# A PSUM bank table, one semaphore for each product, and a new common order in the second phase

## The diff under test

Each product of the second phase has a bank of its own choosing from a table, `BANK_OF`, which gives any bank to any stage. The wait for a free bank is worked out from that table for each sequence, with the lead of the step and the first and last sequence of a kind of product taken into account. Each kind of product has its own semaphore for full. `ORDER` is a new list; steps in it may be marked `-`, which puts them a pass later (here `ptr:3`, `att:3` and `onorm:3`). The transposes at the end of layer 1 (`y0`, `y1`) have bank uses of their own; before, they took the banks of `wd0` and `wd1`, and the output projection waited for their copies. The instructions of each step and their shapes stay as they are.

```diff
@@ class Banks
-    def wait_free(self, eng, done, name):
-
-        signal, k = self.before[name]
-        if not (isinstance(done, int) and done == 0 and k < 0):
-            eng.wait_ge(signal.sem, signal.at(done, k))
-
-    def wait_full(self, eng, done, name):
-
-        bank, k = self.where[name]
-        eng.wait_ge(self.full[bank], done * self.count[bank] + k + 1)
+    def happens(self, use, s):
+        return self.since.get(use[0], 0) <= s < self.count
+
+    def wait_free(self, eng, s, name):
+
+        n = self.at[name]
+        _, bank, lead, *_ = self.uses[n]
+        for back, held in ((0, self.uses[:n]), (-1, self.uses), (-2, self.uses)):
+            found = [use for use in held if use[1] == bank and self.happens(use, s - lead + back + use[2])]
+            if found:
+                name, _, before, _, _, released, k = found[-1]
+                eng.wait_ge(released.sem, released.at(s - lead + back + before - self.since.get(name, 0), k))
+                break
+
+    def wait_full(self, eng, s, name):
+
+        _, _, _, full, k, _, _ = self.uses[self.at[name]]
+        eng.wait_ge(full.sem, full.at(s - self.since.get(name, 0), k))
...
 ORDER = """
-exp:0 hxload:0 score:0.0 mask:0.0 mask:0.1 wo:0 score:0.1 add:0 hxs:0 wo:1 add:1 mask:1.0 score:1.0 x1load:0 rate:0
-psq:0 pq:0 mean:0 cen:0 resload:0 pk:0 pss:0 pt:0.0 rx:0 mask:1.1 score:1.1 rt:0 pnorm:0 pt:0.1 mask:2.0 prate:0
-score:2.0 sq:0 rtc:0 exp:1 att:0 outstore:0 prot:0 vc:0 v:0 rx:1 score:2.1 padd:0 pt:1.0 sqs:0 ptr:0 onorm:0 ptc:0
-var:0 dev:0 mask:2.1 pt:1.1 pq:1 xn:0 pk:1 psq:1 pt:1.2 score:3.0 pss:1 rate:1 pt:1.3 prate:1 store:0 v:1 exp:2 hn:0
-vc:1 pnorm:1 pt:2.0 mask:3.0 att:1 prot:1 score:3.1 padd:1 hns:0 ptr:1 rx:2 ptc:1 onorm:1 rt:1 rtc:1 mask:3.1 pss:2
-rate:2 pq:2 psq:2 pk:2 pt:2.1 prate:2 pnorm:2 pt:2.2 ga:0 exp:3 rtc:2 pt:2.3 rt:2 prot:2 padd:2 vc:2 rate:3 rx:3
-onorm:2 ptc:2 v:2 gated:0 pss:3 gated:1 gelu:0 att:2 pt:3.0 psq:3 gelu:1 prate:3 ptr:2 pt:3.1 pq:3 pk:3 gelu:2 pnorm:3
-gated:2 ga:1 gelu:3 gated:3 vc:3 ga:2 pt:3.2 gated:4 gated:5 v:3 gelu:4 ga:3 ga:4 ga:5 fin:0 prot:3 wd:0 wd:1 gelu:5
-padd:3 sum:0 fin:1 sum:1 pt:3.3 rt:3 ptr:3 turnc:0 turnc:1 turn:0 ptc:3 onorm:3 turn:1 att:3 rtc:3
+ptr-:3 att-:3 onorm-:3 score:0.0 mask:0.0 score:0.1 mask:0.1 score:1.0 add:0 wo:0 rx:0 hxs:0 exp:0 wo:1 mask:1.0 pq:0
+psq:0 pk:0 pt:0.0 score:1.1 rt:0 rate:0 add:1 pss:0 mask:1.1 pnorm:0 pt:0.1 mean:0 cen:0 mask:2.0 prate:0 score:2.0
+prot:0 v:0 rtc:0 sqs:0 score:2.1 att:0 exp:1 sq:0 vc:0 padd:0 pt:1.0 dev:0 mask:2.1 pk:1 psq:1 var:0 ptr:0 ptc:0
+hxload:0 rate:1 prate:1 pq:1 pt:1.1 x1load:0 rx:1 pss:1 pt:1.2 score:3.0 pt:1.3 xn:0 pk:2 v:1 pnorm:1 onorm:0
+score:3.1 mask:3.0 prot:1 store:0 exp:2 padd:1 rtc:1 pt:2.0 pt:2.1 rate:2 mask:3.1 rt:1 vc:1 hns:0 vc:2 v:2 rx:2 hn:0
+ptc:1 pt:2.2 pss:2 onorm:1 gated:0 ptr:1 psq:2 gelu:0 pq:2 att:1 prate:2 rt:2 exp:3 pnorm:2 pt:2.3 ga:0 prot:2 padd:2
+ga:1 onorm:2 rtc:2 gated:1 gated:2 resload:0 rate:3 gated:3 gated:4 ga:2 att:2 gelu:1 rx:3 pk:3 pt:3.0 outstore:0 ga:3
+ptr:2 gelu:2 gated:5 ga:4 gelu:3 ptc:2 gelu:4 ga:5 pq:3 gelu:5 pt:3.1 pss:3 pnorm:3 psq:3 wd:0 prate:3 fin:0 wd:1
+sum:0 prot:3 fin:1 pt:3.2 sum:1 vc:3 padd:3 v:3 pt:3.3 rt:3 turnc:0 turnc:1 rtc:3 turn:0 turn:1 ptc:3
 """
+BANK_OF = """
+s0_0_0:7 s0_0_1:0 wo0:4 s0_1_0:1 s0_1_1:5 wo1:6 s1_0_0:2 s1_0_1:3 q0:4 mean:5 k0:2 pt0_0:0 s1_1_0:3 s1_1_1:7 r0:1
+pt0_1:0 s2_0_0:6 s2_0_1:7 o0:3 v0:4 s2_1_0:0 s2_1_1:1 pt1_0:5 q_t0:6 k_t0:5 var:4 pt1_1:7 q1:0 k1:2 pt1_2:1 s3_0_0:4
+s3_0_1:5 pt1_3:7 v1:0 pt2_0:3 o1:1 s3_1_0:1 s3_1_1:7 q_t1:3 k_t1:0 r1:2 q2:4 k2:6 pt2_1:4 pt2_2:2 g0:3 a0:2 pt2_3:5
+r2:7 v2:5 o2:5 pt3_0:4 q_t2:0 k_t2:2 pt3_1:1 q3:5 k3:6 g1:3 a1:2 g2:0 a2:1 pt3_2:6 v3:5 g3:7 a3:4 g4:5 a4:3 g5:0 wd0:4
+wd1:7 pt3_3:1 r3:2 q_t3:4 k_t3:3 y0:5 y1:7 o3:6
+"""
...
@@ pipeline
-            one_pass(-1, 1, (1,), {1: 0})
-            one_pass(0, 0, (1, 2), {1: 0})
-            passes(1, BATCH - 1, {1: 0, 3: 0})
-            one_pass(BATCH - 1, 1, (1, 2, 3), {1: 1, 3: 0})
-            one_pass(BATCH, 0, (1, 2, 3), {1: 1, 3: 0})
-            passes(BATCH + 1, SEQS - 1, {1: 1, 3: 1})
-            one_pass(SEQS - 1, 1, (2, 3), {3: 1})
-            one_pass(SEQS, 0, (3,), {3: 1})
+            for i in range(-1, SEQS + 1):
+                for name, lead, *at in SCHEDULE:
+                    s = i + lead
+                    layer = s // BATCH
+                    if name in steps and 0 <= s < SEQS and name not in (LAST_LAYER, FIRST_LAYER)[layer]:
+                        steps[name](s, s % 2, layer, *at)
...
@@ project_out
-                if m == 0 and layer == DEPTH - 1:
-                    pe.wait_ge(tokens_done.sem, tokens_done.at(s - BATCH))
```

More of the change, by code:

```diff
@@ L73, with __init__ @@
 class Banks:
[L77 to L88, removed]
-    def tile(self, name):
-        return self.tiles[self.where[name][0]]
-    def wait_free(self, eng, done, name):
-        signal, k = self.before[name]
-        if not (isinstance(done, int) and done == 0 and k < 0):
-            eng.wait_ge(signal.sem, signal.at(done, k))
-    def wait_full(self, eng, done, name):
-        bank, k = self.where[name]
-        eng.wait_ge(self.full[bank], done * self.count[bank] + k + 1)
+    def __init__(self, tiles, uses, count, since):
+        self.tiles, self.uses, self.count, self.since = tiles, uses, count, since
+        self.at = {use[0]: n for n, use in enumerate(uses)}
+    def tile(self, name):
+        return self.tiles[self.uses[self.at[name]][1]]
+    def happens(self, use, s):
[12 more added lines that the diff above has]
+        eng.wait_ge(full.sem, full.at(s - self.since.get(name, 0), k))
     def filled(self, instruction, name):
-        instruction.then_inc(self.full[self.where[name][0]], 1)
+        instruction.then_inc(self.uses[self.at[name]][3].sem, 1)
 def host_constants():
@@ L852 @@
          3: "wo add mean cen sq sqs var dev xn hn hns ga gelu gated wd fin store sum turn turnc x1load outstore"}
-STAGE = {step: stage for stage, steps in STEPS.items() for step in steps.split()}
+LEAD = {1: 1, 2: 0, 3: -1}
+LEAD_OF = {step: LEAD[stage] for stage, steps in STEPS.items() for step in steps.split()}
 FIRST_LAYER, LAST_LAYER = ("store",), ("sum", "turn", "turnc", "x1load", "outstore")
-LEAD = {1: 1, 2: 0, 3: -1}
 ORDER = """
-exp:0 hxload:0 score:0.0 mask:0.0 mask:0.1 wo:0 score:0.1 add:0 hxs:0 wo:1 add:1 mask:1.0 score:1.0 x1load:0 rate:0
@@ L863 @@
-onorm:2 ptc:2 v:2 gated:0 pss:3 gated:1 gelu:0 att:2 pt:3.0 psq:3 gelu:1 prate:3 ptr:2 pt:3.1 pq:3 pk:3 gelu:2 pnorm:3
-gated:2 ga:1 gelu:3 gated:3 vc:3 ga:2 pt:3.2 gated:4 gated:5 v:3 gelu:4 ga:3 ga:4 ga:5 fin:0 prot:3 wd:0 wd:1 gelu:5
-padd:3 sum:0 fin:1 sum:1 pt:3.3 rt:3 ptr:3 turnc:0 turnc:1 turn:0 ptc:3 onorm:3 turn:1 att:3 rtc:3
-"""
-SCHEDULE = steps_of(ORDER)
+ptr-:3 att-:3 onorm-:3 score:0.0 mask:0.0 score:0.1 mask:0.1 score:1.0 add:0 wo:0 rx:0 hxs:0 exp:0 wo:1 mask:1.0 pq:0
+psq:0 pk:0 pt:0.0 score:1.1 rt:0 rate:0 add:1 pss:0 mask:1.1 pnorm:0 pt:0.1 mean:0 cen:0 mask:2.0 prate:0 score:2.0
@@ L870, in stack_pass, with stack_steps @@
+r2:7 v2:5 o2:5 pt3_0:4 q_t2:0 k_t2:2 pt3_1:1 q3:5 k3:6 g1:3 a1:2 g2:0 a2:1 pt3_2:6 v3:5 g3:7 a3:4 g4:5 a4:3 g5:0 wd0:4
+wd1:7 pt3_3:1 r3:2 q_t3:4 k_t3:3 y0:5 y1:7 o3:6
+"""
+def stack_steps(order):
+    for word, *at in steps_of(order):
+        name = word.strip("+-")
+        yield (name, LEAD_OF[name] + word.count("+") - word.count("-"), *at)
+SCHEDULE = list(stack_steps(ORDER))
+BANK = {name: int(bank) for name, bank in (use.split(":") for use in BANK_OF.split())}
 def stack_pass(nc, inp, mod, x1_dram, stack_dram, parts_dram, out):
@@ L889, in stack_pass @@
         banks_all = [ctx.enter_context(nc.psum_tensor(f"b_bank{i}", [P, 512], F32)) for i in range(8)]
-        s_banks = banks_all[4:6]
         squares = sb("squares", [P, 4, P])
@@ L1013, in stack_pass @@
         stored = signal("stored", 1, 16)
+        q_full, k_full = signal("q_full", TILES), signal("k_full", TILES)
+        q_t_full, k_t_full = signal("q_t_full", TILES), signal("k_t_full", TILES)
+        v_full = signal("v_full", TILES)
+        s_full = [signal(f"s_full{i}", 2 * TILES) for i in range(2)]
+        pt_full = signal("pt_full", len(turn_uses))
+        r_full, o_full = signal("r_full", TILES), signal("o_full", TILES)
+        wo_full = signal("wo_full", CHUNKS)
+        mean_full, var_full = signal("mean_full", 1), signal("var_full", 1)
+        g_full, a_full = signal("g_full", HID_CHUNKS), signal("a_full", HID // P)
+        wd_full = signal("wd_full", CHUNKS)
+        turned = signal("turned", 2)
         x1_loaded = signal("x1_loaded", CHUNKS, 16)
         y_done = signal("y_done", CHUNKS)
-        turned = [signal(f"turned{i}", 1) for i in range(2)]
         tokens_done = signal("tokens_done", 2)
@@ L1029, in probs_t_until, with use @@
             return (sum(1 for x in on_act if x[0] <= w), sum(1 for x in on_dve if x[0] <= w))
[L1034 to L1042, removed]
+        uses = []
```

(88 more changed lines are left out.)

## The program it belongs to

```python
def _layer(x, wqkv, qs, ksc, wo, lg, lb, w1, b1, w2, b2):
    h = shift_token(x)
    q, k, v = jnp.split(h @ wqkv, 3, axis=-1)          # 8 heads of 64
    q = l2norm(q) * qs
    k = l2norm(k) * ksc
    q, k = rotary_xpos(q, k)
    o = local_attention(q, k, v)                       # each tile of 128 sees itself and the one before
    x = x + o @ wo
    h = shift_token(x)
    h = (h - mu) / jnp.sqrt(var + 1e-05) * lg + lb     # mu, var over the features
    a, g = jnp.split(h @ w1 + b1, 2, axis=-1)          # HID = 682 each
    return x + (a * jax.nn.gelu(g, approximate=False)) @ w2 + b2

for l in range(DEPTH):                                 # DEPTH = 2
    x = _layer(x, wqkv[l], ...)
x = x_mixer + gb * x
```

## The kernel as it stood

| | |
|---|---|
| median of 3 runs | 4897.71 us (4893.84 to 4898.58) |
| profiled execution | 4896.68 us, span 4894.9 us |
| TensorE (PE) busy | 4425.2 us, 90% of the span |
| VectorE (DVE) busy | 3754.6 us, 77% |
| ScalarE (ACT) busy | 2737.8 us, 56% |
| GpSimd (POOL) busy | 2232.5 us, 46% |
| granted TensorE clock, mean | 0.965 |

### Its profile

One profiled execution on the slowest core, in us unless ns is written; L12 is line 12 of the kernel. 1 busy time (PEld: TensorE's weight loads), 2 busy tenths in 40 slices (PEclk: granted clock), 3 DMA queues, 4 the chain that ended last, 5 costly groups with the idle time before them and its releaser, 6 DMA issues. The chain is left out here.

```text
span 4894.9 us, 60733 instructions
## 1 busy us (share of the span) xinstructions
PE 4425.2 (90%) x19870; PEld 2693.6 (55%) x19870; DVE 3754.6 (77%) x6094; ACT 2737.8 (56%) x5842; POOL 2232.5 (46%) x1060
## 2 busy tenths in 40 slices
PE   5999999999999998379999999999999999999997
PEld 3444444444444443156666666666666666666665
DVE  2999999999999999567667676767667676776763
ACT  3666666666666665135555454555545455554553
POOL 1999999999999999221111111111111111111110
PEclk7999999999999999779999999999999999999999
DMA  1333333333333333400000000001010100001000
GB/s 63 108 109 113 112 108 116 110 113 112 113 113 108 109 112 115 157 14 18 14 27 14 27 14 22 18 14 52 18 56 18 35 18 27 27 18 35 18 31 22
DMA packets 112567, 299.37 MB, mean 61 GB/s; under 512 B 18940, under 2 KB 39008, under 8 KB 111488
## 3 DMA queue, kind: packets, MB, share of 16 engines
q1 hardware_dynamic: 104240, 283.46, 17.4%
q10 hardware_dynamic: 8016, 12.03, 0.7%
HBM read 254.81 MB, written 40.63 MB: 60 GB/s over the span
## 5 line engine op out<-in xcount | busy, mean ns | idle before, releaser
L840 POOL TENSOR_TENSOR a_state<-a_state,a_c_wide 128x1024 f32<-128x1024 f32 x512 | 1194.3, 2363 | 47.5 <-DVE a_state L780 46.1
L561 PE MATMUL a_y_sum<-a_state,a_ident 128*128 128x512 f32 x2048 | 971.6, 612 | 8.8 <-POOL a_state L840 8.8
L1440 POOL TENSOR_TENSOR b_rate_wide<-b_row_rate,b_one 128x512 f32<-128x512 f32 x128 | 133.0, 1039 | 1702.7 <-DVE b_row_rate L1532 1699.2
L780 DVE TENSOR_TENSOR_SCAN a_state<-a_decay,a_slot 128x1024 f32<-128x1024 f32 x320 | 722.3, 2278 | 42.3 <-PE a_y_sum L561 30.5
L1197 PE MATMUL b_bank<-b_w_qkv,b_hx_part 128*128 128x512 f32 x2304 | 637.4, 420 | 125.9 <-DVE b_qk L1476 61.5
L561 PEld LDWEIGHTS a_y_sum<-a_state,a_ident 128*128 128x128 f32 x2048 | 400.6, 198 | 425.4 <-issue 374.9
L1434 POOL TENSOR_TENSOR b_by_cos<-b_qk,b_rotary 128x1024 f32<-128x1024 f32 x128 | 308.0, 2406 | 669.2 <-DVE b_qk L1476 669.2
L1369 ACT ACTIVATE b_scores<-b_scores,b_row_bias 128x256 f32<-128x256 f32 (+1 forms) x1024 | 477.4, 469 | 229.5 <-DVE b_row_bias L1522 229.4
L1197 PEld LDWEIGHTS b_bank<-b_w_qkv,b_hx_part 128*128 128x128 f32 x2304 | 428.5, 195 | 261.7 <-DVE b_qk L1476 82.0
L1312 PE MATMUL b_bank<-b_hn_part,b_w 128*128 128x512 f32 x2112 | 511.9, 397 | 7.0 <-DVE b_hn_part L1453 6.4
L833 POOL TENSOR_TENSOR a_state<-a_u,a_b_wide 128x1024 f32<-128x1024 f32 x192 | 451.0, 2363 | 58.9 <-PE a_y_sum L561 58.0
(11 more groups left out here) (201 smaller groups left out, 7222.0 us busy)
## 6 DMA issues: line engine op xcount, KB each, us to landing
a_c_wide<-bc_rows SPq DMA_DIRECT2D x256, 512.0 KB, 3.6
a_b_wide<-bc_rows SPq DMA_DIRECT2D x96, 512.0 KB, 4.4
b_hx<-stack_rows SPq DMA_DIRECT2D x64, 256.0 KB, 3.9
b_x_res<-stack_rows SPq DMA_DIRECT2D x32, 512.0 KB, 4.3
a_xt<-in_L_attn_x SPq DMA_DIRECT2D x16, 512.0 KB, 5.3
x_rows<-a_x_t SPq DMA_DIRECT2D x16, 512.0 KB, 5.3
stack_rows<-a_h_t SPq DMA_DIRECT2D x16, 512.0 KB, 5.3
stack_rows<-b_xc SPq DMA_DIRECT2D x16, 512.0 KB, 2.9
```

The lines of the kernel that those rows point to most:

```text
L561: last = nc.tensor.matmul(y_sum[dd][:], ident[:], state[state_ring.slot[q]][:, i, :], start=False, stop=(j == GROUPS - 1 and i == GROUP - 1))
L780: nc.vector.tensor_tensor_scan(flat(h), flat(factor), flat(term), 0.0, ALU.mult, ALU.add).then_inc(scan_done.sem, 1)
L840: nc.gpsimd.tensor_tensor(h[:], h[:], c_wide[c_ring.slot[q // 2]][:], ALU.mult).then_inc(cmul_done.sem, 1)
```

## Expected

The prediction took TensorE to bound the kernel where the change acts. About 80 us won from bank waits, about 30 us less for the new order's net effect, gave a 50 us gain: 4,846 us, range 4,775 to 4,903.

## Timing with the edit

Run time went down by 3.3%.

The median fell from 4896.3 us (4 runs) to 4737.36 us (4733.27 to 4738.86, 4 runs): 159 us less, a ratio of 0.9674 with a 95% interval of 0.9657 to 0.9691. The first phase is as it was: the first load of the second phase begins at 2066.83 us before and at 2068.09 us after. All of the gain lies in the second phase, 2,828 us long before and 2,669 us after.

The account below looks back on a forecast made before the run.

Parts of the forecast that it names:

- TensorE bounds the second phase: Where the change acts, TensorE is busy 940 us in 1000, against 697 us on VectorE; only its idle 60 us can be won.
- The ceiling of some 165 us: Most that could be won in the second phase: TensorE's idle share, 0.06, times about 2,800 us.
- the prediction's other premise: In the second phase every product stays as it is, so TensorE's busy time, 940 us in 1000, stays.
- most of 29.3 us in 1000: Bank waits before a projection (17.2 us) and a score (12.1 us) mostly go through the table, about 80 us over the phase.
- win a little: Only the new order can shorten data waits before transposes (15.6 us), attention product (9.3) and output projection (3.2); a little gain.
- about 30 us in new waits: New order opens waits in the second phase; net gain 50 us, about 30 us less than the banks alone could give.
- the granted clock of 0.99 to 1.00: TensorE's clock in the 1000 us stretches of either layer, read from the profile beside its 940 us busy time.
- The feared case: Steps set too close behind VectorE or ScalarE: 1 us net new waits per pass, about 4,930 us; slower by over 0.2%: 0.19.

## Afterwards

### Why the prediction missed

The prediction was 4,846 us (4,775 to 4,903), a gain of 50 us. The kernel took 4737.36 us, a gain of 159 us, outside the range. The main cause of the gain is the new order of TensorE's work: where TensorE stood and waited for data from VectorE and ScalarE, the order puts products whose input is ready. These waits for data, 28.1 us in 1000 us before, are gone after, and a full pass takes 4.45 us less, 129 us over the 29 full passes. The order needs the free banks to do so: with four of the table's entries taken back, most of the gain is lost. With the old order put back and a free choice of banks kept, the kernel took 4896.57 us, no gain at all.

**Right in the main: TensorE bounds the second phase, and the time in which it stands is what can be won.** TensorE was busy for 940 us in 1000. With one projection of k no longer ahead of the projection it used to precede, one wait grew by 1.40 us and each pass by 1.4 us. The ceiling of some 165 us lay close to the 159 us measured, but only by luck: about 2.1 us of idle time in a pass are still there (27 us in 1000), and the prediction's other premise, that TensorE's busy time stays, missed. That time fell by 62 us with the same instructions. A transpose of 128 columns starts 0.107 us after the one before it, but its record lasts 0.272 us, so some 0.165 us of every stop behind one counts as busy. If a product is called late when it starts over 0.15 us after the last record's end less 0.165 us, TensorE stood for about 6.4 us in a pass before, at 8 places, where the profile shows 5.1 us of idle time, and for about 2.6 us after, at 3 places, where it shows 2.1 us. These are estimates from the starts. They account for 0.8 of the 1.4 us by which a pass's busy time fell (79.7 to 78.3 us in layer 0); the falls of the clock add about 12 us over the phase, and the rest is not traced. The Trainium skill, "TensorE: Matmul & The Clock Gate", section "Single matmul latency", gives a single bf16 matmul at the full clock a fixed part of about 166 ns on top of the time for its columns; the 0.165 us between record and spacing agree, though these are float32 products and the profile models the ends of its matmul records.

**Wrong: that the table would take away most of 29.3 us in 1000, some 80 us over the phase.** This is the step that failed, and it failed twice. First, the table that came with the change takes little of it away: TensorE's waits for a bank are 26.7 us in 1000 after, with 14.6 of the 17.2 us still there before the projection, whose bank is still the one that the normalisation of q and k reads. The table of the diff says so: `q1` and `v1` both have bank 0. Second, such waits were worth little in the old order. With a table under which no product waited for a bank, they did vanish, but 26.9 of the 29.3 us came back at the next waits for data: before the transposes of q and k the wait rose from 15.6 to 29.5 us, and before the attention product from 9.3 to 22.3 us. The old order had the next step that needs data close behind each wait for a bank. At the transposes that data came from a chain of 6.3 us on VectorE that took as long with the free table as without it, so the wait for the bank only stood in front of a wait that was there anyway. A pass without a fall of the clock was 0.7 us shorter, more falls took that back, and the kernel took 4896.57 us, as before. The wait was priced as if it were alone.

**Wrong: that the order could "win a little" and would cost about 30 us in new waits.** The order was treated as a side effect of the table. It is the other way round: it removed the waits for rotated data (15.6 us), before the attention product (9.3 us) and before the output projection (3.2 us), at the price of one new wait of 9.2 us in 1000. The ways in which it does so were in the diff: `pk:2` stands ahead of `v:1`, three pairs of scores stand ahead of the output projection. Each holds banks longer: the most in use at once rose from 6 to 8, and stage 1 came to hold 4 where it could hold 2. When four entries of the table made the first three pairs of scores share two banks again, with the order as new, the kernel took 4878.46 us, 141 us more.

**Read, but priced at nothing: the clock.** The prediction named the granted clock of 0.99 to 1.00 and gave it no term. In the kernel before, TensorE's granted clock fell to half nine times between 2200 and 4600 us, and a pass with a fall was 1.2 to 1.7 us longer. In the kernel after it never fell in that stretch. That is some 12 us of the gain. A change of the waits can also add falls. With the scores on shared banks two waits of 1.48 and 1.09 us were followed by a stretch of 15 us with a granted clock of 0.77, and the 16 matmuls of the output projection took 9.24 us in place of 7.13. The same page of the Trainium skill, section "A second HAM failure mode: psum-queue depth-cycling", tells of a bf16 kernel in which short, frequent idle times between groups of matmuls, with PSUM banks cycled in each iteration, made the clock swing between its two levels. The traces here agree that it can fall where waits are short: nine times before, where the longest listed wait is 1.4 us. They do not put it down to waits for banks: the old order with a free table had no such wait and the most falls, 25, against 22 with shared score banks, 9 before and none after.

The feared case, new waits of 1 us in a pass beyond what is saved and 4,930 us, did not come: the one new wait is 0.7 us in a pass. The semaphore for each kind of product played no part: with the old order and the old banks but the new semaphores the kernel took 4899.14 us, a ratio of 1.0003 to before. What a table would give that spares the new order its last 26.7 us of waits for banks was not tried.

### What to carry to other kernels

A wait for a buffer is worth taking away only as far as the next wait for data allows: look at what the engine does next in its own list, and when that input is ready, before the wait is priced. Buffers and program order are one decision. Here more banks under the same order gave 0 us, and the order that runs ahead lost most of its gain when four bank entries were taken from it. When a diff replaces an engine's whole order, compare the two lists at the places of the largest waits, to see what now stands in front of each, and look in a new table for the product that each one has to wait for. Count the falls of the clock in each run too, since they can hide a gain (some 20 us won and 21 us lost with the free table in the old order) or add to a loss.

### What was not expected of the hardware

- The granted clock fell although no single wait of TensorE was longer than 1.4 us between 3500 and 4500 us of the kernel before. Fewer stops did not mean fewer falls: with the free table in the old order TensorE stood at 6 places in a pass and not at 8, with single waits of up to 2.1 us, and had 25 falls and not 9, at nearly the same busy share (941.3 and 940.6 us in 1000). What sets the number stays open.
- Between 2200 and 4600 us falls of two lengths are seen. One of 3.4 us made a pass 1.3 us longer in the kernel before and about 1.7 us longer with the scores on shared banks, where one of 6.8 us made it 3.2 to 3.6 us longer.
